# A decoder layer with a key-value expert lookup: holding back half of each output product into the next group's gather

### What does this kernel compute?

```python
x = layernorm(x + gated_scan(x))                    # sigmoid gates, tanh values, scan along time
x = layernorm(x + wkv(time_decay, time_first, k=x, v=ctx))   # RWKV recurrence with a running maximum
h = W_down @ silu(W_up @ x + b_up) + b_down         # 256 -> 1024 -> 128
sim = (W_q @ h) . keys                              # 8 heads, two halves of 45 keys each
scores, idx = top_k(sim, 8)                         # per half; then the best 8 of 64 sums
z = silu((h . down_embed[indices]) * softmax(sc))   # 64 experts of 2025 per token
out = layernorm(x + sum(z * up_embed[indices]))     # 8 sequences x 128 tokens x 256
```

### What does the change do?

TensorE: quarters 0 to 3 of `outp` stay among the `z` steps, and quarters 4 to 7 go behind the gathers of the next round (for the last two groups, behind the gathers at the end). The gather's banks become 3, 4, 2, 7 instead of 6, 7, 2, 1, so that none is held by the second half of the output product. The output norm of a group, its statistics and its store move into the next round on every engine; the first layer's mean and variance move behind the first `z` steps. VectorE: both `best` calls stand together ahead of the last two `wcols`, and all four `row` compares stand ahead of `wkv2` and `wkv3`, where rows 2 and 3 stood behind `wkv3`. In the prologue `wkv2(1)` moves behind the choices.

```diff
-        ps_gather = (bank[6], bank[7], bank[2], bank[1])
+        ps_gather = (bank[3], bank[4], bank[2], bank[7])
...
                 turn_rows(experts, 3)
+                if not first_group(experts):
+                    store(experts - 1)
                 rows(mixers)
                 turn_rows(mixers, 0)
                 turn_rows(mixers, 1)
-                store(experts)
...
-
-                    nc.scalar.activation(warm[:, 0:1], eps[:, 0:1], ACT.Silu)
+
+            def silu_table():
+                nc.scalar.activation(warm[:, 0:1], eps[:, 0:1], ACT.Silu)
...
-            def out_stats(g, r):
-                if r == PAR - 1:
-                    act.wait_ge(s_vo, g * PAR + PAR)
-                    nc.scalar.activation(vo[:, :], mv[:, :, 1], ACT.Sqrt, bias=eps[:, 0:1]).then_inc(s_ro, 1)
+            def out_stats(g):
+
+                act.wait_ge(s_vo, g * PAR + PAR)
+                nc.scalar.activation(vo[:, :], mv[:, :, 1], ACT.Sqrt, bias=eps[:, 0:1]).then_inc(s_ro, 1)
 
             def one_round(experts, mixers, ahead):
 
 
                 mean(mixers, 1)
                 var(mixers, 1)
+                if not first_group(experts):
+                    out_stats(experts - 1)
+                silu_table()
                 weigh(experts, 0)
+                up(mixers, 0)
                 weigh(experts, 1)
-                for n in range(4):
+                for n in range(1, 4):
                     up(mixers, n)
                 down(mixers)
                 if ahead is not None:
                     attn(ahead)
                 spread(experts, 0)
-                for n in range(1, 6):
+                for n in range(1, 5):
                     spread(experts, n)
                     turned(experts, n - 1)
                 indices(mixers)
-                spread(experts, 6)
-                turned(experts, 5)
+                for n in range(5, NBANK):
+                    spread(experts, n)
+                    turned(experts, n - 1)
+                turned(experts, NBANK - 1)
+                z_step(mixers, 0)
+                z_step(mixers, 1)
                 if ahead is not None:
                     mean(ahead, 0)
-                spread(experts, 7)
-                turned(experts, 6)
+                z_step(mixers, 2)
                 if ahead is not None:
                     var(ahead, 0)
-                turned(experts, 7)
-                for i in range(4):
-                    z_step(mixers, i)
+                z_step(mixers, 3)
                 choose2(mixers)
+                z_step(mixers, 4)
                 keep(mixers)
-                z_step(mixers, 4)
+                z_step(mixers, 5)
+                z_step(mixers, 6)
                 if ahead is not None:
                     uk_sum(ahead)
-                z_step(mixers, 5)
+                for i in range(7, 10):
+                    z_step(mixers, i)
                 if ahead is not None:
                     wkv1(ahead)
-                for i in range(6, 8):
-                    z_step(mixers, i)
                 slots(mixers)
-                for i in range(8, 10):
-                    z_step(mixers, i)
-                out_stats(experts, 0)
-                out_stats(experts, 1)
...
 
+            out_stats(GROUPS - 2)
+            silu_table()
             weigh(GROUPS - 1, 0)
             weigh(GROUPS - 1, 1)
...
+            def out_norms(g):
+                for r in range(PAR):
+                    out_norm(g, r)
 
             def one_round(experts, mixers, ahead):
 
 
+                mean(mixers, 1)
                 gather(experts, 0)
-                mean(mixers, 1)
                 gather_sum(experts, 0)
                 gather(experts, 1)
                 gather_sum(experts, 1)
                 weigh1(experts, 0)
                 var(mixers, 1)
-                weigh2(experts, 0)
                 gather(experts, 2)
                 gather_sum(experts, 2)
-                wcols(experts, 0)
-                wcols(experts, 1)
+                if not first_group(experts):
+                    out_stats(experts - 1, 0)
+                    out_stats(experts - 1, 1)
+                weigh2(experts, 0)
                 gather(experts, 3)
                 gather_sum(experts, 3)
                 weigh1(experts, 1)
+                if not first_group(experts):
+                    out_norms(experts - 1)
+                wcols(experts, 0)
                 weigh2(experts, 1)
+                wcols(experts, 1)
                 best(mixers, 0)
+                best(mixers, 1)
                 wcols(experts, 2)
-                best(mixers, 1)
+                wcols(experts, 3)
                 if ahead is not None:
                     scan(ahead)
-                wcols(experts, 3)
+                choose1(mixers)
                 if ahead is not None:
                     mean(ahead, 0)
-                choose1(mixers)
                 choose2(mixers)
-                if ahead is not None:
-                    var(ahead, 0)
                 choose3(mixers)
                 choose4(mixers)
                 if ahead is not None:
+                    var(ahead, 0)
                     wkv1(ahead)
+                for n in range(NQ):
+                    row(mixers, n)
+                if ahead is not None:
                     wkv2(ahead)
-                row(mixers, 0)
-                row(mixers, 1)
-                if ahead is not None:
                     wkv3(ahead)
-                row(mixers, 2)
-                row(mixers, 3)
                 col(mixers)
-                out_stats(experts, 0)
-                out_stats(experts, 1)
-                out_norm(experts, 0)
-                out_norm(experts, 1)
                 restart()
 
 
@@ -987,16 +997,16 @@
             mean(1, 0)
             var(1, 0)
             wkv1(1)
-            wkv2(1)
             best(0, 0)
             best(0, 1)
             choose1(0)
             choose2(0)
             choose3(0)
             choose4(0)
-            wkv3(1)
+            wkv2(1)
             for n in range(NQ):
                 row(0, n)
+            wkv3(1)
             col(0)
             restart()
             for g in range(GROUPS - 1):
@@ -1006,20 +1016,24 @@
                 gather(GROUPS - 1, n)
                 gather_sum(GROUPS - 1, n)
             weigh1(GROUPS - 1, 0)
+            out_stats(GROUPS - 2, 0)
+            out_stats(GROUPS - 2, 1)
+            out_norms(GROUPS - 2)
+            out_restart()
             weigh2(GROUPS - 1, 0)
+            gather(GROUPS - 1, 2)
+            gather_sum(GROUPS - 1, 2)
             wcols(GROUPS - 1, 0)
             wcols(GROUPS - 1, 1)
-            for n in range(2, NQ):
-                gather(GROUPS - 1, n)
-                gather_sum(GROUPS - 1, n)
+            gather(GROUPS - 1, 3)
+            gather_sum(GROUPS - 1, 3)
             weigh1(GROUPS - 1, 1)
             weigh2(GROUPS - 1, 1)
             wcols(GROUPS - 1, 2)
             wcols(GROUPS - 1, 3)
             out_stats(GROUPS - 1, 0)
             out_stats(GROUPS - 1, 1)
-            out_norm(GROUPS - 1, 0)
-            out_norm(GROUPS - 1, 1)
+            out_norms(GROUPS - 1)
             restart()
 
...
         @block.tensor
@@ -1064,9 +1078,9 @@
                     pe.wait_ge(s_w_up, 16)
                 if j == 0:
                     pe.wait_ge(s_zpart[2], g * NBANK + BASE)
-                if j >= 2 and not first_group(g):
-
-                    pe.wait_ge(s_gused, (g - 1) * NQ + j - 1)
+                if j != 2 and not first_group(g):
+
+                    pe.wait_ge(s_gused, (g - 1) * NQ + (1, 2, 0, 4)[j])
                 pe.wait_ge(s_ln, g * 2 + 2)
                 for c in (2 * j, 2 * j + 1):
                     for k in range(KC):
@@ -1141,8 +1155,6 @@
                 if n == 0:
                     pe.wait_ge(s_zpart[2], g * NBANK + NBANK + BASE)
                     pe.wait_ge(s_ast, g * NBANK + BASE)
-                if n == 3:
-                    pe.wait_ge(s_ob, g * PAR + BASE)
                 pe.wait_ge(s_ohr, g * NQ + n + 1)
                 for i in range(QP):
                     t = n * QP + i
@@ -1156,6 +1168,8 @@
                 if n == 0:
                     pe.wait_ge(s_gused, g * NQ + NQ)
+                if n == 1:
+                    pe.wait_ge(s_ob, g * PAR + BASE)
                 if n % 2 == 0:
                     pe.wait_ge(s_ohrT[n // 2], g * 16 + 16)
                     pe.wait_ge(s_wcol, g * NQ + n // 2 + 1)
@@ -1201,14 +1215,23 @@
                 if quarter == 3:
                     last.then_inc(s_out, 1)
+            def outp_of_last(g, n):
+
+                if not first_group(g):
+                    outp(g - 1, n)
+
             def one_round(experts, mixers, ahead):
                 gather(experts, 0)
+                outp_of_last(experts, 4)
+                gather(experts, 1)
+                outp_of_last(experts, 5)
+                gather(experts, 2)
                 mean(mixers, 1)
```

(51 more changed lines are left out.)

### What did one profiled run look like?

The page is one execution under the profiler, slowest core; times in us unless marked ns, Lnnn a source line. Parts: engine busy times, 40 slices in busy tenths (PEclk is TensorE's granted clock), DMA queues, the critical chain, the costliest instruction groups (busy, mean ns, idle before and its releaser), DMA issues.

```text
span 446.1 us, 12810 instructions
## 1 busy us (share of the span) xinstructions
PE 356.4 (80%) x5592; PEld 305.7 (69%) x5592; DVE 291.3 (65%) x949; ACT 174.7 (39%) x327; POOL 37.7 (8%) x38
## 2 busy tenths in 40 slices
PE   5440794294899988996899979998999699978885
PEld 4230482263788767995797767987986589878785
DVE  2279546997574489899580799899726972746101
ACT  2351154292012286771203466940134566401520
POOL 7005104001000000060000000130000000000000
PEclk9675589596556998997559989995579899955999
DMA  8900100008918200099219000594090007914600
GB/s 261 343 1 0 47 1 1 1 0 330 243 25 130 62 3 1 17 388 196 46 28 164 2 3 2 199 287 109 4 190 2 3 3 291 254 51 89 107 1 24
DMA packets 75783, 43.61 MB, mean 98 GB/s; under 512 B 68944, under 2 KB 72528, under 8 KB 73424
## 3 DMA queue, kind: packets, MB, share of 16 engines
q1 hardware_dynamic: 74672, 41.21, 37.1%
q0 software_dynamic: 480, 1.57, 1.6%
q10 hardware_dynamic: 576, 0.01, 0.1%
HBM read 24.83 MB, written 1.18 MB: 58 GB/s over the span
## 4 chain that ended last, share of the span: by engine, by line
PE 69%; DVE 15%; issue 6%; DMA 4%; ACT 4%; SPq 1%; DVEq 0%; ACTq 0%
PE bank L1028 50%; PE bank L1199 13%; DVE sidx L784 3%; PE bank L1118 2%; PE bank L1180 2%; DMA oh_row<-oh_row 2%; DVE sval L779 2%; SPq L332 1%; DMA oh_row<-a_scratch 1%; DVE bb L760 1%; DMA wa<-attn_WT 1%; PE bank L1195 1%; DVE wcol L899 1%; DVE rstd L702 1%; DVE y L716 1%
## 5 line engine op out<-in xcount | busy, mean ns | idle before, releaser
L1028 PE MATMUL bank<-Z,oh_row 128*64 128x16 bf16 x3072 | 81.9, 204 | 20.7 <-issue 13.9
L1028 PEld LDWEIGHTS bank<-Z,oh_row 128*64 128x64 bf16 x3072 | 79.6, 149 | 26.8 <-issue 26.6
L1199 PE MATMUL bank<-ue,A 128*128 128x256 f32 x256 | 61.5, 388 | 0.0
L1199 PEld LDWEIGHTS bank<-ue,A 128*128 128x128 f32 x256 | 59.0, 307 | 2.5
L533 ACT CAST Z<-bank 128x512 bf16<-128x512 f32 x96 | 50.3, 598 | 21.8 <-PE bank L1028 16.7
L1028 PE MATMUL bank<-hT,deT 128*128 128x256 f32 x128 | 36.4, 411 | 13.6 <-DVE sidx L784 13.6
L1028 PEld LDWEIGHTS bank<-hT,deT 128*128 128x128 f32 x128 | 31.5, 306 | 16.2 <-issue 15.5
L1028 PE MATMUL bank<-aa,wup 128*128 128x256 f32 x128 | 38.1, 468 | 0.5 <-DVE aa L704 0.5
L1028 PEld LDWEIGHTS bank<-aa,wup 128*128 128x128 f32 x128 | 30.5, 242 | 7.1 <-issue 1.2
L899 DVE TENSOR_TENSOR wcol<-oh_col,w 64x1536 bf16<-64x1536 bf16 x32 | 30.4, 951 | 7.3 <-PE bank L1028 6.9
L864 DVE TENSOR_SCALAR oh_row<-oh_row,row_id 128x4096 bf16<-128x4096 bf16 x16 | 23.9, 1516 | 16.5 <-DMA oh_row<-a_scratch 16.4
(11 more groups left out here) (152 smaller groups left out, 530.4 us busy)
## 6 DMA issues: line engine op xcount, KB each, us to landing
oh_row<-a_scratch SPq DMA_DIRECT2D x16, 1024.0 KB, 7.7
ue<-up_embed SPq DMA_DIRECT2D x1, 2048.0 KB, 11.8
wup<-W_upT SPq DMA_DIRECT2D x1, 1024.0 KB, 7.5
deT<-down_embed_T SPq DMA_DIRECT2D x1, 1024.0 KB, 7.2
out<-AT SPq DMA_DIRECT2D x4, 256.0 KB, 3.4
xT<-xT_in POOLq DMA_DIRECT2D x3, 256.0 KB, 7.8
vT<-ctxT_in POOLq DMA_DIRECT2D x3, 256.0 KB, 8.1
wa<-attn_WT SPq DMA_DIRECT2D x1, 512.0 KB, 4.2
```

The costliest lines, as they stand in the source:

```text
L1028: return nc.tensor.matmul(out_, lhsT, rhs, start=start, stop=stop)
L1199: last = nc.tensor.matmul(ps_out[r][:, 0:D], A[:, r, b, :], ue[:, b, :], start=False, stop=b == NB - 1, skip_group_check=True)
```

### What were the times without the change?

| | us |
|---|---|
| median of 3 runs (445.43 to 447.85) | 446.52 |
| the profiled execution's own time | 447.92 |
| its span in the trace | 446.1 |
| TensorE matmul (PE) busy | 356.4 (80%) |
| VectorE (DVE) busy | 291.3 (65%) |
| ScalarE (ACT) busy | 174.7 (39%) |
| `gather` matmuls, 3072 | 81.9 |
| `outp` matmuls, 256 (32 quarters) | 61.5 |
| TensorE waits put to "issue" on the matmul helper's line | 20.3 |
| TensorE waits for the y of the gated scan (line 718), three times | 7.3 |

### Faster or slower?

The kernel now needs 1.4% more time.

The changed kernel takes 452.61 us (median of four runs, 451.05 to 452.86) against 446.06 us: ratio 1.0137, 95% interval 1.0101 to 1.0173, so 1.4% slower. The profiled execution took 451.05 us, its fastest; the one of the kernel before took 447.92 us, its slowest at that time, so the two spans, 448.9 and 446.1 us, lie closer together than the medians do.

A forecast was written before the change was run, and what follows sets the result against it. The prediction took TensorE to bound the kernel where the change acts; 446.5 - 12 (gain of the rounds) + 8 (loss in the last group) = 442.5, so predicted 442 us, range 426 to 455.

The forecast's parts named there:

- The wait for VectorE in the last group: Before the last group's first spread: about 10 us exposed instead of 1, loss about 9 us, 8 after a filled stall.
- The gain of the rounds: In three rounds, recovered stalls and scan waits less about 1 us: gain about 4 us a round, 12 us in all.
- Stalls of the gather: TensorE's stops inside the gather, filled by quarters of the output product: about 2 to 3 us recovered in each round.
- Scan waits: TensorE's wait for the scan's y before the first layer's mean, moved behind first z steps: 1 to 2 us a round.
- about 1 us a round: Cost in the rounds because both best calls precede the third wcols and y comes later: about 1 us each.
- The clock, let cancel: In the gather, a held quarter at 1.2 GHz costs some 1.6 us more; an earlier clock return for up offsets it.
- The other ways forecast for the clock: Held quarters all at 1.2 GHz, no stall recovered: about 455 us; clock held up through the gathers: below 430.

### Why was the prediction wrong?

**The main cause.** The change is 1.4% slower because of two waits side by side in the last group, which has no later work to hide them. The output norm of the third group moved into it. VectorE takes this norm ahead of its own gathers 2 and 3, but TensorE issues the norm's last input behind all four gathers: VectorE idles for 17.17 us and the first spread starts 10.29 us late. And the store of that norm stands on SyncE's queue behind two transposes, which start only after the last gather and hold the queue for about 10 us; ScalarE's first copy needs the store's buffer. With the held quarters put ahead of gather 2 alone the kernel took 454.0 us, with the store put ahead of the transposes alone 453.36 us, with both 445.21 us, against 452.61 us as changed and 444.9 to 446.1 us before. Moving the held quarters also made them 2.8 us cheaper (10.0 us instead of 12.8), since more of them ran at the higher clock; no run separates that share from the wait for VectorE.

**The wait for VectorE in the last group: right.** The prediction summed statistics, norm, weights, gather, wcols and gather to about 10 us instead of 1, and the loss to 8 us in all; the trace has the wait at 10.29, and removing both waits brought 7.4 us (6.4 by the ratios to the kernel before). The Trainium skill, "TensorE: Matmul & The Clock Gate", section "Architectural detail: the array is 16× 32×32, not 1× 128×128", says that VectorE's queue is strictly first in, first out; the trace agrees, since gather 2's product lay ready at 392.8 and was read at 407.29.

**What it missed there.** It read the order of VectorE and TensorE in the last group, and not SyncE's. The store's wait was hidden behind the other one, so it adds nothing to the sum as long as both stand; it only makes a repair of the other wait alone worthless.

**The gain of the rounds, put at 12 us: this step failed.** The prediction expected 2 to 3 us of stalls and 1 to 2 us of scan waits from each of three rounds, less about 1 us; that adds up to 2 to 4 us, and it took the upper end, three times. With both waits removed the kernel only equals the one before (ratio 0.9994, 0.996 to 1.0027). In the traces the last gather starts, after allowing 7.8 us for the moved quarters, 6.2 us earlier in the changed kernel's profiled run, 3.5 and 2.0 us with either wait removed alone, and 2.9 us (383.57 - 372.89 - 7.8) with both, not 12. The rounds are not alike: of the three, only the second and third have held quarters, and only the first and second have a scan to wait for. Point by point:

- Stalls of the gather, put at 2 to 3 us recovered in each round: none in total. TensorE's unexplained waits there are 13.9 us before and 12.5 after, with 2.5 more now inside the quarters. The second round did what was forecast, 6.18 us before and 3.07 after. The third rose from 1.83 to 2.97 us, the last group went from 3.46 to 3.15. The first round has no held quarter to fill with, and its stalls rose from 2.48 to 5.81 us.
- Scan waits, put at 1 to 2 us a round in three rounds: 7.3 us fell to 3.7, as forecast in two rounds (the third has no scan). Against that, on the spreads, where the prediction allowed about 1 us a round, waits for ScalarE's copy of A rose from 0.8 to 3.8 us, and the longest wait among the spreads of each round, now for the third wcols behind both best calls, went from 0.75, 0.75 and 3.69 us to 1.30, 1.31 and 5.18 us.
- A gain that it did not count: moving wkv2 behind the choices let the first z start at 80.87 instead of 86.33 us (TensorE's wait for the choices in front of it fell from 13.6 to 8.7). Nearly all of it was lost in the first gather, which became 4.9 us longer: 3.3 us by the stalls above and 1.6 by a wait for the squares, now with nothing in front of the variance. The second group's up product starts at 134.98 instead of 135.79 us.

The first round's gather on TensorE's timeline, in the kernel before and then in the changed one:

```profile
113.74 0.98 PE L1028 MATMUL bank<-Z,oh_row 128*64 128x16 bf16 x30 [1.60 <-issue]
114.65 2.07 PE L1028 MATMUL bank<-y,mean_w 128*128 128x256 f32 x4
...
125.81 10.05 PE L1028 MATMUL bank<-Z,oh_row 128*64 128x16 bf16 x359 [0.60 <-issue]
```

```profile
107.87 3.58 PE L1042 MATMUL bank<-Z,oh_row 128*64 128x16 bf16 x128 [1.41 <-issue]
113.79 3.59 PE L1042 MATMUL bank<-Z,oh_row 128*64 128x16 bf16 x128 [2.34 <-issue]
119.44 4.70 PE L1042 MATMUL bank<-Z,oh_row 128*64 128x16 bf16 x158 [2.06 <-issue]
...
127.75 2.07 PE L1042 MATMUL bank<-sq,mean_w 128*128 128x256 f32 x4 [1.61 <-ACT sq L470]
```

Before, the mean and the variance, 2.07 us each, stood between these gathers; now three gathers run without a break. That the two used to cover the stalls fits the rows, but no run puts them back, so that is not shown.

**The clock, let cancel: it did, and the reason is shown in part.** The held quarters paid 10.9 us for the lower level of 1.2 GHz (72.4 - 61.5), as much as 3.79 us for one against 1.95, where the prediction put 1.6 more. Gather and up matmuls took 7.3 and 3.3 us less; over the third round's gather stage, quarters included, the granted clock rose from 0.58 to 0.83. With no quarter among the gathers the gather's matmuls were back at 81.3 us, so their gain comes from holding. The up product kept most of its gain in that run (35.5 us against 38.1 before and 34.8 as changed), so the larger part does not come from holding; from what, is open. That the two sides came out equal was not worked out beforehand; it is luck. The other ways forecast for the clock, a loss of the whole or a gain to under 430 us, did not come.

So the sum failed on one term: 12 us of gain that came out between 0 and about 6, against a loss in the last group near the forecast size.

### What carries over to other kernels?

When work is carried over from one round into the next, walk through the last round by itself, on every queue: there the carried work meets no other stage, and an in-order engine that takes it first holds back what is ready. A DMA that frees a buffer belongs ahead of transposes that wait for something later. If a repair moves nothing, look right behind the place for a second wait of the same length before dropping the theory.

### What was unexpected of the hardware?

Two row transposes kept SyncE's queue for 10.3 us (9.7 to 10.5 us over the traces), so with the quarters moved alone a store of 0.6 us behind them, ready since 397, left at 415. Four dense quarters among the gathers brought the granted clock back for the work behind them: over the second round's 32 up matmuls it was 1.00 in all five traces that hold quarters there, 0.84 in the run that holds none in the rounds and 0.75 before the change. In the third round it was 0.82 to 1.00 in those five, 0.81 without holding and 0.72 before. The gather's stalls have a regular distance: in the first round of the changed kernel they come 128 matmuls apart. What TensorE waits for in them no run shows.
